# A five-pass graph kernel: sums of squares moved to ScalarE, scaling moved to VectorE, rounds 1 and 3 re-ordered, gathers of the last round eight chunks ahead

## The edit

- Dense rows: `dense_products` on ScalarE makes one square for each of a unit's four columns, each with an accumulator output that is the sum of squares; `dense_sums` on VectorE no longer reduces. All units are scaled by VectorE (`scaled_by_act` is always false).
- Round 2 gets 97 ticks between its chunks instead of 86, round 3 so many fewer.
- Round 3: `MO` of the next chunk is made earlier, `HOP3` has three buffers, the dense ticks stand between a chunk's row sums and the refining of its root.
- Round 1: exponents and weighted messages are made one chunk ahead, intermediate results of the division are written to PSUM (`UP`) instead of SBUF, the squares are summed by ScalarE by accumulator output, and `row_s.by` is gone.
- Round 4: eight gather buffers, four of them in the dense input tiles `DX`; the scatters begin after eight chunks have been gathered.
- Round 0: the order of dense work among the chunk's work is another.

```diff
-    plan = [(0, [1] * (NCH - 1) + [0], 5), (1, [0] * NCH, 6), (2, spread(86, NCH - 2) + [0, 0], 6)]
+    plan = [(0, [1] * (NCH - 1) + [0], 5), (1, [0] * NCH, 6), (2, spread(97, NCH - 2) + [0, 0], 6)]
...
+        V4 = V + [t[:, k:k + C, :] for t in DX for k in (0, C)]
...
+        UP = pair[:, 0:C * D].rearrange("p (t d) -> p t d", d=D)
...
         def scaled_by_act(k):
-            return k % 2 == 1
+            return False
...
@@ gpsimd, round 4
-                    if r == 4 and has(n - 4):
-                        pool.wait_ge(turned, turns.no[4, n - 4, "v", len(groups(real(n - 4))) - 1] + 1)
-                    gather(V[gv.slot(r, n)], row_i, first_col(r, n), real(n), table[r], gv, r, n)
...
-                    if r == 4 and has(n - 3):
-                        scatter(n - 3)
...
+                    ahead = len(V4)
+                    if n == 4:
+                        pool.wait_ge(d_turned, UNITS)
+                        pool.wait_ge(d_arg, ND)
+                    if has(n - ahead):
+                        pool.wait_ge(turned, turns.no[4, n - ahead, "v", len(groups(real(n - ahead))) - 1] + 1)
+                    gather(V4[g4.slot(4, n)], row_i, first_col(4, n), real(n), table[4], g4, 4, n)
+                    if n == ahead - 1:
+                        dense_stored(pool)
+                    if has(n - ahead + 1):
+                        scatter(n - ahead + 1)
...
@@ scalar, dense_products
                     if k > 1:
-                        act.wait_ge(d_red, k - 1)
-                    act.activation(DSQ[k % 2][:, 0:m, :], y, ACT.Square,
-                                   scale=(1 + EPS / 2) * float(D) ** -0.5).then_inc(d_sq, 1)
+                        act.wait_ge(d_sq, k - 1)
+                    for j in range(m):
+                        last = act.activation(DSQ[k % 2][:, j, :], y[:, j, :], ACT.Square, scale=(1 + EPS / 2) * float(D) ** -0.5,
+                                              accum_out=d_sum[d % 2][:, at + j:at + j + 1])
+                    last.then_inc(d_sq, 1)
...
@@ scalar, round 1
-                        last = act.activation(SQ1[:, at:at + m, :], by_rows(psX[1 - b][h], m), ACT.Square)
...
+                        for k in range(m):
+                            last = act.activation(SQ1[:, at + k, :], psX[1 - b][h][:, k * D:(k + 1) * D], ACT.Square,
+                                                  scale=float(D) ** -0.5, accum_out=row_s.t[:, 5, at + k:at + k + 1])
...
@@ scalar, round 3
+            own_first(0)
+            for n in range(NCH + 2):
+                ticks = list(TICK[3, n]) if has(n) else []
                 normalise(3, n - 2)
...
+                own_first(n + 1)
+                dense(ticks[:1])
                 row_root(3, n - 1)
-                dense(TICK[3, n] if has(n) else ())
+                dense(ticks[1:])
...
@@ vector, dense_sums
-                if k is not None:
...
-                    dve.wait_ge(d_sq, k + 1)
-                    me.send(dve.tensor_reduce(d_sum[d % 2][:, at:at + m], DSQ[k % 2][:, 0:m, :], AX, ALU.add), d_red)
...
@@ vector, round 1
-                    then(dve.tensor_tensor(U3[:, 0:w, :], AG[1][b][:, 0:w, D:2 * D], GZ[:, 0:w, :], ALU.mult))
...
+                    then(dve.tensor_tensor(up, AG[1][b][:, 0:w, D:2 * D], GZ[:, 0:w, :], ALU.mult))
+                    then(dve.scalar_tensor_tensor(out=up, in0=up, scalar=-2.0, in1=GZ[:, 0:w, :], op0=ALU.add, op1=ALU.mult))
+                    then(dve.tensor_tensor(up, AG[1][b][:, 0:w, 0:D], up, ALU.mult))
...
@@ vector, round 3
                     row_sums(3, n - 1, SQ3, edeg1[:, at:at + w])
+                dense(ticks)
+                if has(n - 1):
                     after(dve, root, 3, n - 1)
                     after(dve, upd, 3, n - 2)
                     me.send(refine_of(row_s, 0, w), norm, 3, n - 1)
-                if has(n):
-                    dense(TICK[3, n])
```

More of the change, by code:

```diff
@@ L264, in build @@
         MM = [carve(C, D) for k in range(2)]
-        LZ, GZ, U2, U3, SQ1 = (carve(C, D) for _ in range(5))
+        LZ, GZ, SQ1 = (carve(C, D) for _ in range(3))
         MO = [carve(C, D, again=k == 0) for k in range(2)]
-        HOP, HOP3 = ([carve(C, D) for k in range(2)] for _ in range(2))
+        HOP, HOP3 = [carve(C, D) for k in range(2)], [carve(C, D) for k in range(3)]
         SQ3 = carve(C, D)
@@ L272, in build @@
         XB = [carve(C, D) for k in range(2)]
-        M4 = [carve(C, W4) for k in range(2)]
+        M4 = [t[:, :, :].rearrange("p t d -> p (t d)")[:, 0:C * W4].rearrange("p (t d) -> p t d", d=W4) for t in DY[0:2]]
         XA = [carve(C, D) for k in range(2)]
@@ L305, in build @@
         one_s = sb("one_s", [P, 12])
-        bank = [ctx.enter_context(nc.psum_tensor(f"bank{i}", [P, 512], F32)) for i in range(8)]
+        bank = [ctx.enter_context(nc.psum_tensor(f"bank{i}", [P, 512], F32)) for i in range(6)]
+        pair = ctx.enter_context(nc.psum_tensor("pair", [P, 1024], F32))
+        bank += [pair[:, 0:512], pair[:, 512:1024]]
+        UP = pair[:, 0:C * D].rearrange("p (t d) -> p t d", d=D)
         psT = [bank[0], bank[1]]
@@ L365, in build @@
         q_copied, v_copied, ke_read = signal("q_copied", r4="real"), signal("v_copied", r4="real"), signal("ke_read", r4="real")
-        gv = Ring(sems("gv", 4), {r: real for r in ROUNDS})
+        gv = Ring(sems("gv", 4), {r: real for r in ROUNDS[:4]})
+        g4 = Ring(sems("g4", len(V4)), {4: real})
         gx = Ring(sems("gx", 4), {0: wide_of})
@@ L390, in landed, with dense_stored @@
                 eng.wait_ge(ring.sem(r, n), ring.value(r, n))
+        def dense_stored(eng):
+            for k in range(3):
+                eng.wait_ge(d_stored[k], 16 * len(range(k, ND, 3)))
         def by_rows(psum, m):
@@ L584, in _ @@
                 for n in range(NCH + lag):
+                    if r == 3:
+                        load_second(n + 3)
                     store_sums(r, n)
@@ L685, in _ @@
                         after(pool, run, r, n - 4)
-                    if r == 4 and has(n - 4):
-                        pool.wait_ge(turned, turns.no[4, n - 4, "v", len(groups(real(n - 4))) - 1] + 1)
-                    gather(V[gv.slot(r, n)], row_i, first_col(r, n), real(n), table[r], gv, r, n)
-                    if r == 4 and n == 3:
-                        for k in range(3):
-                            pool.wait_ge(d_stored[k], 16 * len(range(k, ND, 3)))
-                    if r == 4 and has(n - 3):
-                        scatter(n - 3)
[L694 to L698, removed]
+                    if r < 4:
+                        gather(V[gv.slot(r, n)], row_i, first_col(r, n), real(n), table[r], gv, r, n)
+                        continue
+                    ahead = len(V4)
[9 more added lines that the diff above has]
+                        scatter(n - ahead + 1)
+                if r < 4:
+                    ends(r)
+            for n in range(LAST - len(V4) + 2, LAST - 2):
+                scatter(n)
+            ends(4)
+            for n in range(LAST - 2, NCH):
+                scatter(n)
         @block.tensor
@@ L827, in _ @@
             for n in range(NCH):
-                ticks = list(TICK[0, n])
-                for i in ticks:
+                first, second = TICK[0, n][:1], TICK[0, n][1:]
+                for i in first:
                     dense_std(i)
@@ L832, in _ @@
                 look_up(n, 1)
+                for i in first:
+                    dense_times(i)
                 after(pe, x1_root, 0, n)
                 turn(VX[gv.slot(0, n)], 0, n, "x", D + 2)
-                for i in ticks:
+                for i in first:
                     dense_turn(i)
@@ L838, in _ @@
                 messages(n)
+                for i in second:
+                    dense_turn(i)
                 look_up(n, 3)
-                for i in ticks:
+                for i in second:
+                    dense_std(i)
                     dense_times(i)
@@ L880, in _ @@
                 parts = groups(real(n))
-                landed(pe, gv, 4, n)
-                turn(V[gv.slot(4, n)], 4, n, "v")
+                landed(pe, g4, 4, n)
+                turn(V4[g4.slot(4, n)], 4, n, "v")
                 landed(pe, xe, 4, n)
@@ L950, in dense_products @@
                     act.activation(DY[d % 3][:, at:at + m, :], y, ACT.Copy)
+                    if at == 0 and d > 1:
+                        act.wait_ge(d_arg2, d - 1)
                     if k > 1:
-                        act.wait_ge(d_red, k - 1)
-                    act.activation(DSQ[k % 2][:, 0:m, :], y, ACT.Square,
-                                   scale=(1 + EPS / 2) * float(D) ** -0.5).then_inc(d_sq, 1)
+                        act.wait_ge(d_sq, k - 1)
[3 more added lines that the diff above has]
+                    last.then_inc(d_sq, 1)
             def dense_roots(i):
@@ L1052, in _ @@
                 ticks = list(TICK[0, n]) if has(n) else []
-                for i in ticks:
```

(102 more changed lines are left out.)

20 lines of the change are left out of this document (8 added, 12 removed).

## What the kernel has to compute

```python
# N = 100000 nodes of D = 96, E = 25000 edges; dst is sorted
x = _layernorm(x + segment_sum(x[src] @ W0 + b0, dst) / max(deg, 1))                  # round 0
m = relu(x[src]) + 1e-7                                                              # round 1
a = exp(m) / segment_sum(exp(m), dst)[dst]
x = _layernorm(x + (x + segment_sum(a * m, dst)) @ W1 + b1)
h = hop(hop(x))      # hop(h) = segment_sum(norm * h[src], dst), self loops included # rounds 2 and 3
x = _layernorm(x + h)
K, V, Q, Ea = x @ Wk + bk, x @ Wv + bv, x @ Wq + bq, edge_attr @ We + be             # round 4
s = exp(clip(sum_per_head(K[src] * Q[dst] / sqrt(12) * Ea), -5, 5))
x = _layernorm(x + segment_sum(V[src] * s, dst) / (segment_sum(s, dst) + 1e-6))
```

## Baseline

| stretch of the span | us | VectorE busy | ScalarE busy | GpSimd busy | DMA share |
|---|---|---|---|---|---|
| round 0, from 170 to 450 | 280 | 219.0 | 224.9 | 214.2 | 0.59 |
| round 1, 548 to 868 | 320 | 251.3 | 192.2 | 227.2 | 0.48 |
| round 2, 868 to 1155 | 287 | 239.2 | 234.1 | 194.2 | 0.79 |
| round 3, 1155 to 1520 | 365 | 281.3 | 298.3 | 207.2 | 0.63 |
| round 4, 1520 to 1700 | 180 | 110.7 | 81.1 | 107.2 | 0.30 |
| round 4, 1700 to 2089 | 389 | 260.8 | 184.6 | 294.6 | 0.27 |

### Its profile

The page is one execution under the profiler, slowest core; times in us unless marked ns, Lnnn a source line. Parts: engine busy times, 40 slices in busy tenths (PEclk is TensorE's granted clock), DMA queues, the critical chain, the costliest instruction groups (busy, mean ns, idle before and its releaser), DMA issues.

```text
span 2089.4 us, 27429 instructions
## 1 busy us (share of the span) xinstructions
PE 1222.2 (58%) x6275; PEld 1078.0 (52%) x6275; DVE 1559.8 (75%) x5391; ACT 1384.7 (66%) x4089; POOL 1418.2 (68%) x1391
## 2 busy tenths in 40 slices
PE   2445545454476676777776656666228665656562
PEld 2434545444354554667676645555127654545552
DVE  6878778777588888688887678888627867677674
ACT  1677887877666666578888688888725554545552
POOL 6777777776377777277774676665052777777776
PEclk9877777777555555566756555555566677777776
DMA  3556656564545545388877566665432323323221
GB/s 113 163 188 202 207 168 220 164 219 139 189 140 175 164 161 175 125 266 288 293 256 274 181 234 242 232 236 207 161 99 79 101 91 96 101 86 101 83 64 35
DMA packets 129307, 351.10 MB, mean 168 GB/s; under 512 B 32344, under 2 KB 36279, under 8 KB 129146
## 3 DMA queue, kind: packets, MB, share of 16 engines
q1 hardware_dynamic: 84970, 283.30, 37.8%
q0 software_dynamic: 44176, 66.06, 13.2%
HBM read 167.79 MB, written 182.91 MB: 168 GB/s over the span
## 4 chain that ended last, share of the span: by engine, by line
POOL 35%; ACT 17%; DVE 15%; issue 15%; PE 11%; DMA 6%; SPq 1%; DVEq 0%; POOLq 0%; ACTq 0%
POOL V L629 20%; POOL out_dram L664 10%; POOL XD L629 5%; DVE AG L1422 3%; PE bank L775 3%; PE bank L730 3%; ACT OT L1006 2%; PE bank L723 2%; ACT DY L979 2%; ACT space L1040 2%; ACT space L1132 2%; DVE din_st L1367 2%; DMA XD<-table 2%; ACT DXT L940 1%; ACT OT L1008 1%
## 5 line engine op out<-in xcount | busy, mean ns | idle before, releaser
L629 POOL DMA_INDIRECT V<-table,row_i x784 | 816.8, 1042 | 335.5 <-issue 251.4
L775 PE MATMUL bank<-w1x,DXT 97*128 97x96 f32 x1564 | 330.1, 383 | 160.2 <-ACT DSQ L953 113.0
L775 PEld LDWEIGHTS bank<-w1x,DXT 97*128 97x128 f32 x1564 | 313.0, 296 | 180.1 <-issue 146.6
L723 PE MATMUL bank<-ident,V 128*98 128x128 f32 (+1 forms) x392 | 92.3, 413 | 361.5 <-ACT plain_guess L1023 188.5
L922 ACT ACTIVATE XT<-bank 96x512 f32<-96x512 f32 (+1 forms) x246 | 143.6, 591 | 218.0 <-PE bank L723 217.0
L664 POOL DMA_INDIRECT out_dram<-OT,out_i x197 | 208.9, 1060 | 101.0 <-issue 59.4
L723 PEld LDWEIGHTS bank<-ident,V 128*98 128x98 f32 (+1 forms) x392 | 70.0, 193 | 375.5 <-ACT plain_guess L1023 196.4
L629 POOL DMA_INDIRECT V<-in_x,src_i x196 | 192.6, 983 | 64.8 <-issue 59.1
L629 POOL DMA_INDIRECT XD<-in_x,xd_i x197 | 192.5, 977 | 60.0 <-issue 59.7
L745 PE MATMUL bank<-ident,DX 128*96 128x128 f32 x782 | 189.4, 391 | 0.0
L1422 DVE SCALAR_TENSOR_TENSOR AG<-AG,keep_fwd,space 128x96 f32<-128x96 f32 (+1 forms) x392 | 144.9, 370 | 14.9
(11 more groups left out here) (243 smaller groups left out, 3218.7 us busy)
## 6 DMA issues: line engine op xcount, KB each, us to landing
DX<-in_x SPq DMA_DIRECT2D x39, 960.0 KB, 6.8
out_dram<-DY SPq DMA_DIRECT2D x39, 960.0 KB, 5.5
table<-space SPq DMA_DIRECT2D x96, 384.0 KB, 2.7
table<-OT SPq DMA_DIRECT2D x96, 384.0 KB, 4.5
XD<-table SPq DMA_DIRECT2D x96, 384.0 KB
sums<-AG SPq DMA_DIRECT2D x72, 384.0 KB
sums<-AG SPq DMA_DIRECT2D x24, 768.0 KB
V<-table,row_i POOLq DMA_INDIRECT x784
```

The costliest lines, as they stand in the source:

```text
L629: pool.indirect_dma_start(out=to[:, j, :], out_offset=None, in_=of, in_offset=bass.IndirectOffsetOnAxis(ap=indices[:, at + j:at + j + 1], ...
L723: last = pe.transpose(psT[k % 2][0:rows, j * P:(j + 1) * P], of[:, at + j, :], ident[:, :])
L775: last = pe.matmul(y_bank(k)[:, j * D:(j + 1) * D], DXT[d % 2][:, c * P:(c + 1) * P], w1x[0:D + 1, :], start=True, stop=True)
```

## Measured

The kernel now needs 2.6% less time.

The changed kernel takes 2031.49 us, median of four runs (2028.72 to 2037.32), against 2087.3 us (2081.09 to 2092.59, four runs): ratio 0.9737, 95% interval 0.9701 to 0.9774, 56 us less. The profiled execution took 2033.79 us, its span is 2032.0 us. Busy shares: VectorE 73%, ScalarE 69%, GpSimd 69%, TensorE 60%.

A forecast was written before the change was run, and what follows sets the result against it. GpSimd's queue was taken to bound rounds 0, 1 and 4, with ScalarE busiest in round 3; 38 + 18 + 3 + 15 - 20 = 54 us off gave 2032 us, range 1988 to 2065.

The forecast's parts named there:

- Round 4: Last round, bound by GpSimd's queue: 32 more gathers fill the 40.27 us pause before the first scatter, 38 us off.
- Round 1: Bound by GpSimd: fewer VectorE operations with both inputs in SBUF win some 0.7 us per chunk, 18 us in all.
- the one from "GpSimd needs less" to "the round takes less": Round 1: with GpSimd as its bound, quicker gathers were to shorten the round itself by 18 us.
- Round 2: With 103 units instead of 92, ScalarE's work becomes 302 us where the round took 287: 20 us added.
- 45 us of ScalarE's time: Round 2: the dense split's extra ScalarE work, 0.44 us more per unit, in 234 + 23 + 45 = 302 us.
- Round 3: ScalarE as busy as before, but fewer waits by the new order and less on VectorE: 15 us off.
- the price of the squares: Dense rows on ScalarE: four accumulating squares with accumulator reads take 1.5 us per unit instead of 0.48.
- the 32 us that I added for ScalarE: Round 3: extra ScalarE work from the dense rows' new split, at 0.44 us more per unit.
- fewer waits: Round 3: the new order reduces waits, part of the 15 us off; no size of its own.
- The term for the moved ticks: Round 3 gets 11 dense units fewer: minus 23 us of ScalarE's work.
- The case that I named against me: Rounds 2 and 3: each accumulating square costs ScalarE 0.3 us more, adding 60 to 90 us; kernel near 2100 us.

## Afterwards

### Why the prediction was right, and where only its sum was

I forecast 2032 us and the kernel took 2031.5. The cause of the 56 us is twofold, and each part was taken back alone. With the last round's gathers four chunks ahead again instead of eight, the changed kernel took 2063.7 us: filling GpSimd's pause before its first scatter is worth 32 us by these medians, 26 by the length of the round. With round 3 in its old order it took 2062.9 us: the order is worth 31 us, 28 by the length of the round. Round 1, in which the change cost 8 us, takes some of that back. What the change seems to be about, ScalarE summing the squares and VectorE scaling all units, is worth nothing that can be measured in the kernel's time: with the old split the kernel took 2035.1 us (2022 to 2037), and with old order and old split 2062.1 against 2062.9 with the old order alone. Nor are the 11 ticks moved from round 3 to round 2: with them back the kernel took 2031.5 us.

**Round 4: right.** I said that GpSimd issues its 393 transfers with 0.30 us between them, that its only long pause is the 40 us before the first scatter, and that 32 gathers of 1.24 us would fill it, for 38 us. The pause is gone and the round is 29.7 us shorter, of which 25.6 are the gathers. What I left out is that the pause would in part come back at the other end: near the end of the round only scatters are left, the last chunks come a little late, and GpSimd waits 5.6 and 8.0 us that it did not wait before.

**Round 1: the gathers became quicker as forecast, the round did not.** I said that GpSimd sets this round, that its gathers are drawn out beside VectorE's operations with both inputs in SBUF, and that fewer of those win 18 us. GpSimd's groups in round 1, kernel before and changed kernel:

```profile
L629 POOL DMA_INDIRECT V<-table,row_i x196 | 226.3, 1154 | 77.7 <-issue 77.7
```

```profile
L637 POOL DMA_INDIRECT V<-table,row_i x196 | 201.1, 1026 | 77.0 <-issue 58.8 <-DMA table<-space 17.6 <-ACT space L1116 0.6
```

That is 25 us less of GpSimd's time, and yet the round took 8 us more. The step that failed is the one from "GpSimd needs less" to "the round takes less", which takes GpSimd for the only limit. The kernel before had a second one of the same length. From 716 us to the end of the round its chain of waits does not touch GpSimd (start, us, what):

```profile
751.27 0.97 DVE space L1551
...
752.28 1.94 PE bank L723 x8
754.22 3.57 PE bank L730 x16
...
758.21 0.84 ACT space L1101
...
759.08 0.85 ACT space L1103
...
760.12 0.97 DVE space L1547
...
763.10 0.97 DVE space L1551
```

VectorE's four operations for the divisor (L1547 to L1551) are followed by TensorE's transposes and products, these by ScalarE's squares and, behind them, its logarithm (L1101) and exponent (L1103) for the divisor, and these by the four operations of the next chunk: 763.10 - 751.27 = 11.83 us. The change took this loop apart, but its new order put eight accumulating squares (1.95 us) between the exponents and the finished rows, which TensorE waits for, and that makes another loop of 11.6 to 12.3 us a chunk, again without GpSimd. GpSimd was done early and then stood 38.6 us for the last sums, where it had stood 9.9. With the finished rows written before the squares the round took 297.5 us instead of 329.9, the kernel 1999.5 us, and GpSimd's queue set the round. So the 18 us could be had, and more: 24.5 against the kernel before. How much of these is the quicker gathers and how much the old loop, which is gone as well, no run separates.

**Round 2: nearly right, for half the reason.** I added ScalarE's work up to 302 us, set it against the 287 us that the round took, and added 20 us; it was 28. Of these 22 are the 11 more ticks, as putting them back shows. The squares, which I charged with 45 us of ScalarE's time, cost the round 1.5 us (314.0 against 312.5 us with the old split), too little to tell from what one execution differs from another. ScalarE was busy for 255 of the 314 us, so its work is not what sets this round. The 4 to 5 us that are left no run explains.

**Round 3: the size was far off, 15 us forecast and 63 measured.** Two terms were wrong. The first is the price of the squares: I took four as 4 x 0.29 + 4 x 0.082 = 1.5 us, and the changed kernel's timeline shows 0.89, against 0.37 for one square over the whole unit in the kernel before (the next instruction starts that much later). ScalarE gets 0.52 us more there and 0.53 less from the scaling (four columns take 1.06 us in the timeline of the kernel before, for every second unit), so the 32 us that I added for ScalarE are none; the new split even takes 7 us off round 3. The mistake in reading was to divide a group's busy time, 52.9/182, from an instruction with another form (a scale read from SBUF), and to add the read as if it stood behind the square. The second is the order. I put "fewer waits" at what was left to make 15. The waits gave the number: ScalarE stood 33.4 us for the row sums, and with the old order put back alone it stood 34.5 us and round 3 took 28 us more. The term for the moved ticks, 23 us, was right: 24.6.

The case that I named against me, squares dearer by 0.3 us each, was added up wrongly too: rounds 2 and 3 hold 181 units of four squares, and 724 x 0.3 is 217 us, not 60 to 90. It did not arise, since a square with its read takes 0.22 us.

The total was right because the errors cancelled: 48 us too little gain in round 3, 26 us too much in round 1, 8 too little cost in round 2 and 8 too much gain in round 4. That is luck, and the closeness of the number says little about the reasoning behind rounds 1 and 3.

### What to carry to other kernels

A wait that the busiest engine meets once per chunk, in front of its other work, is worth a forecast of its own: read the engine's waits before its busy share. Here ScalarE waited 33 us for the row sums, and the new order won 28; it took out most of that wait and put a smaller one, 12 us for the root, in its place. An in-order queue that is full except for one pause, as GpSimd's in round 4, can win what fits into that pause when it works further ahead, here 26 of 40 us, since new pauses can open at its end. When the limit of a round is relieved, follow the chain of waits through the whole round and ask which loop comes next and how near it is: in round 1 one with the same 11.8 us a chunk stood in the trace before the change, the change put another of 12.0 in its place, and one instruction group moved out of that was worth 32 us.

### What the runs showed of the hardware

ScalarE's accumulator output is two rows in the trace, the square (220 to 290 ns) and its read (190 to 250 ns), but within a unit a new square with its read starts every 0.22 us, so summing 96 elements this way costs about half of what the two rows' lengths add up to.

A gather on GpSimd takes longer beside some operations of VectorE. These are rows of the changed kernel's timeline in round 1; at 644.47 us VectorE multiplies two operands from SBUF (L1599), and after 645.47 us it works with one operand in PSUM:

```profile
644.75 1.49 POOL L637 DMA_INDIRECT V<-table,row_i  x1 [0.30 <-issue]
646.55 0.94 POOL L637 DMA_INDIRECT V<-table,row_i  x1 [0.30 <-issue]
```

```profile
644.47 0.97 DVE L1599 TENSOR_TENSOR pair<-AG,space 128x768 f32<-128x768 f32 x1
645.47 0.97 DVE L1600 SCALAR_TENSOR_TENSOR pair<-pair,space 128x768 f32<-128x768 f32 x1
646.47 0.96 DVE L1601 TENSOR_TENSOR pair<-AG,pair 128x768 f32<-128x768 f32 x1
```

The gather beside the first takes 1.49 us, the one beside the third 0.94. In the kernel before, where all four operations had both inputs in SBUF, one gather took 1.68 us. Over the whole of round 1 the 40 gathers that lie mostly beside the last two of the four operations (L1601 or L1602) took 0.94 or 0.95 us each in the changed kernel; in the kernel before, the 24 beside the last two (L1550 or L1551) took 1.56 to 1.69. The Trainium skill, "SBUF — State Buffer", section "Who interferes with whom", says that a VectorE instruction with two SBUF inputs contends with a GpSimd instruction that reads SBUF, and that one with at most one SBUF input, outside the two-port performance modes, does not. This trace agrees, if a gather counts as a GpSimd instruction that reads SBUF, which the page does not say. Moving one operand of three operations to PSUM goes with a fall of the mean gather of the round from 1154 to 1026 ns; the round's new order moved the operations against the gathers as well, and no run separates the two.
